# A routed mixture of experts followed by a gated recurrence: x turned by TensorE for six groups, other section sizes, another order of units

### What does this kernel compute?

```python
# layer 0: shared expert + top 2 of 8 routed experts, on every token
shared = silu(xf @ w1) * (xf @ w3) @ w2
s = sigmoid(concat([xf, tf]) @ router_W)              # tf: cond, per sequence
_, topk_idx = top_k(s + router_bias, 2)
gates = s_sel / (s_sel.sum() + 1e-09)
h = gelu(einsum('nc,ech->enh', xf, W1e));  y = einsum('enh,ehc->enc', h, W2e)
routed = einsum('ne,enc->nc', combine, y)
x = x + (shared + routed) / 3
# layer 1: 256 steps, one after the other; z_t is x of step t
def step(h, z_t):
    gate = sigmoid(h @ Wh.T + z_t @ Wz.T + b)
    return tanh(h * (1 - alpha) + gate * z_t)
out = x + hs                                          # hs: h after every step
```

### What was edited?

Four things change together. TensorE transposes the float32 tokens of groups 0 to 5 (eight 128x128 transposes to a group) into PSUM banks, and ScalarE and VectorE write the high and low halves from there; before, all 16 groups were turned by transposing DMAs of the halves. The sections have 12, 12, 12, 12, 12 and 4 tiles instead of 8, 12, 12, 12, 12 and 8. From the fourth section on, the expert units of a section come before its shared units. The routed sums of nine groups go through a spare bank by transposes; before, those of 14 groups did, by float32 products with a scaled identity, and the remaining groups' sums are added by products into the bank of the shared result. The loads of expert weights are issued unit by unit, the first clearing of slots waits for two weight conversions, and the tables of the recurrence's places are redone: the steps whose last matmuls (`STEP`) are placed in unit 152 or later number 22 of 256, instead of 55.

```diff
-SECTIONS = (8, 12, 12, 12, 12, 8)
+SECTIONS = (12, 12, 12, 12, 12, 4)
...
-ORDER = ((SHARED, 0, 0, 8), (SHARED, 1, 0, 4), (EXPERT, 0, 0, 12), (SHARED, 1, 4, 12), (EXPERT, 1, 0, 16),
-         (SHARED, 2, 0, 12), (EXPERT, 2, 0, 16), (SHARED, 3, 0, 12), (EXPERT, 3, 0, 16),
-         (SHARED, 4, 0, 12), (EXPERT, 4, 0, 16), (EXPERT, 5, 0, 12), (SHARED, 5, 0, 8))
+ORDER = ((SHARED, 0, 0, 12), (SHARED, 1, 0, 4), (EXPERT, 0, 0, 16), (SHARED, 1, 4, 12), (EXPERT, 1, 0, 16),
+         (SHARED, 2, 0, 8), (EXPERT, 2, 0, 16), (SHARED, 2, 8, 12), (EXPERT, 3, 0, 16), (SHARED, 3, 0, 12),
+         (EXPERT, 4, 0, 16), (SHARED, 4, 0, 12), (EXPERT, 5, 0, 8), (SHARED, 5, 0, 4))
...
-AHEAD = [FIRST_SHARED[_q] < FIRST_PAIR[section_of(_q * GROUP)] for _q in range(N_GROUPS)]
+AHEAD = [_q < TILE0[3] // GROUP for _q in range(N_GROUPS)]
 FINISH = [FIRST_SHARED[_q] + GROUP for _q in range(N_GROUPS)]
-for _q, _u in zip(range(14), (27, 31, 51, 54, 57, 79, 82, 85, 107, 110, 113, 137, 140, 143)):
+for _q, _u in enumerate((36, 39, 42, 60, 62, 65, 83, 86, 89)):
     FINISH[_q] = _u
 SUM_AT = {_q: [FINISH[_q] + 2, FINISH[_q] + 3] for _q in range(N_GROUPS) if AHEAD[_q]}
 
...
-HOME = [0, 1, 2, 3, None] + [(_q - 1) % 4 for _q in range(5, N_GROUPS)]
-PLACE = [0, 1, 2, 3, 4, 0, 1, 2, 5, 3, 4, 0, 1, 2, 5, 3]
-PREP_UNIT = dict(zip(range(N_GROUPS), (-1, -1, -1, -1, 3, 18, 22, 27, 44, 52, 54, 72, 80, 82, 100, 108)))
-LOGITS_UNIT = [1, 10, 31, 58, 86, 114]
-RANKS_AFTER = [3, 3, 4, 4, 4, 4]
+PREP_UNIT = dict(zip(range(N_GROUPS), (-1, -1, 1, 3, 16, 17, 20, 30, 31, 40, 52, 53, 76, 78, 85, 106)))
+LOGITS_UNIT = [2, 9, 34, 56, 90, 112]
+RANKS_AFTER = [3, 3, 3, 4, 4, 4]
 NEXT_LEAD = 5
...
 SCATTER_AT = [[_f + _j * _a // _b for _j in range(_n)] for _n, _f, _a, _b in zip(
-    SECTIONS, (6, 16, 38, 64, 92, 120), (1, 1, 1, 1, 1, 1), (2, 2, 1, 1, 1, 1))]
+    SECTIONS, (7, 17, 39, 63, 96, 118), (1, 1, 1, 1, 2, 1), (2, 1, 1, 1, 3, 1))]
 GATHER_AT = [[_f + _j * _a // _b for _j in range(_n)] for _n, _f, _a, _b in zip(
-    SECTIONS, (24, 48, 76, 104, 133, 144), (1, 1, 1, 1, 3, 1), (2, 2, 2, 2, 4, 2))]
+    SECTIONS, (32, 56, 80, 100, 128, 148), (1, 1, 1, 1, 1, 1), (2, 2, 2, 2, 2, 2))]
...
PE_AT = {
...
-    (151, 16): ((FILL, 52), (FILL, 53), (HIGH, 200), (STEP, 200),), (153, 1): ((HIGH, 201),),
...
+    (152, 6): ((STEP, 235),), (153, 3): ((HIGH, 236),), (153, 4): ((STEP, 236),),
...
         def turned(eng, q):
 
-            eng.wait_ge(s_xs[q % NXP], (q // NXP + 1) * (16 * GROUP))
+            if q < N_TURN:
+                eng.wait_ge(s_xslo, KC * (q + 1))
+            else:
+                eng.wait_ge(s_xs[q % NXP], len(range(q, N_TURN - 1, -NXP)) * (16 * GROUP))
+
+        def tokens_free(eng, q):
+
+            eng.wait_ge(s_xlo, 2 * q + 2)
+            if q < N_TURN:
+                eng.wait_ge(s_turnx, q + 1)
+
+        def turn_banks(q):
+
+            return y_ps if q == 1 else gate_ps
...
-        CONV_SLOT = [-1, -1, 0, 1, 2, 4, 6, 7, 8, 9, 10]
-        N_FIRST = 4
+        CONV_SLOT = [-1, -1, 0, 2, 4, 6, 8, 9, 10, 11, 13]
+        TURN_UNIT = {2: 1, 3: 3, 4: 5, 5: 7}
+        N_TURN = TILE0[2] // GROUP
...
             def prepare(at):
-                for q in range(N_FIRST, N_GROUPS):
+                for q in range(NXT, N_GROUPS):
                     for i in range(2):
                         if PREP_UNIT[q] + i == at:
-                            turn_x(q, (2 * i, 2 * i + 1))
+                            if q >= N_TURN:
+                                turn_x(q, (2 * i, 2 * i + 1))
                             if i == 1 and q + NXT < N_GROUPS:
                                 load_x(q + NXT)
...
-            turn_x(0)
             for n in range(N_ACT_LOADS, NSTAGE):
                 load_weight(n)
-            turn_x(1)
-            load_weight(NSTAGE)
-            load_weight(NSTAGE + 1)
-            turn_x(2)
-            load_weight(NSTAGE + 2)
-            turn_x(3)
-            for q in range(NXT, N_FIRST):
-                load_x(q + NXT)
...
-            for q in range(NXT):
-                turned(pool, q)
+            pool.wait_ge(s_conv, N_ACT_LOADS)
...
+            def turn_high(q):
+
+                act.wait_ge(s_turnx, q + 1)
+                for k in range(KC):
+                    nc.scalar.activation(xs[:, q, 0, k, :], turn_banks(q)[k][:], ACT.Copy, scale=0.5).then_inc(s_xshi, 1)
+
...
+            def turn_low(q):
+
+                for k in range(KC):
+                    dve.wait_ge(s_xshi, KC * q + k + 1)
+                    dve.scalar_tensor_tensor(xs[:, q, 1, k, :], turn_banks(q)[k][:], 0.5, xs[:, q, 0, k, :],
+                                             ALU.mult, ALU.subtract).then_inc(s_xslo, 1)
...
-                dve.scalar_tensor_tensor(part, by_token(spare), HALVED, part,
+                dve.scalar_tensor_tensor(part, by_token(spare), 0.5, part,
                                          ALU.mult, ALU.add).then_inc(s_z, 1)
...
                     if kc == 0:
                         pe.wait_ge(s_r, q * GROUP + j + 1)
-                    last = mm(spare[:, j * P:(j + 1) * P], r_sum[:, j, kc * P:(kc + 1) * P], ident_keep[:], True, True)
+                    last = pe.transpose(spare[:, j * P:(j + 1) * P], r_sum[:, j, kc * P:(kc + 1) * P], ident[:])
                 last.then_inc(s_half if kc == 0 else s_y, 1)
...
+                for q in TURN_UNIT:
+                    if u.i == TURN_UNIT[q]:
+                        turn_tokens(q)
...
+            def turn_tokens(q):
+
+                pe.wait_ge(s_x[q % NXT], (q // NXT + 1) * 16)
+                if q > 1:
+                    pe.wait_ge(s_xslo, KC * q)
+                for k in range(KC):
+                    for j in range(GROUP):
+                        last = pe.transpose(turn_banks(q)[k][:, j * P:(j + 1) * P], x_tok[:, q % NXT, j, k * P:(k + 1) * P],
+                                            ident[:])
+                last.then_inc(s_turnx, 1)
...
+            turn_tokens(0)
+            turn_tokens(1)
```

More of the change, by code:

```diff
@@ L107 @@
[L107 to L111, removed]
@@ new lines @@
+    (52, 3): ((STEP, 22),), (52, 10): ((HIGH, 23),), (52, 11): ((STEP, 23),),
+    (53, 1): ((FILL, 8), (FILL, 9), (HIGH, 24), (STEP, 24),), (53, 8): ((HIGH, 25),), (53, 9): ((STEP, 25),),
+    (54, 3): ((HIGH, 26),), (54, 4): ((STEP, 26),), (54, 11): ((HIGH, 27),), (54, 12): ((STEP, 27),),
+    (55, 5): ((HIGH, 28),), (55, 6): ((STEP, 28),), (55, 12): ((HIGH, 29), (STEP, 29),), (56, 2): ((HIGH, 30),),
+    (56, 4): ((STEP, 30),), (56, 15): ((HIGH, 31),), (56, 16): ((STEP, 31),),
+    (56, 18): ((FILL, 10), (FILL, 11), (HIGH, 32), (STEP, 32),), (56, 29): ((HIGH, 33),), (56, 30): ((STEP, 33),),
@@ new lines @@
+    (103, 14): ((STEP, 127),), (103, 16): ((FILL, 34), (FILL, 35), (HIGH, 128), (STEP, 128),),
+    (104, 3): ((HIGH, 129),), (104, 4): ((STEP, 129),), (104, 10): ((HIGH, 130),), (104, 11): ((STEP, 130),),
+    (104, 18): ((HIGH, 131),), (105, 1): ((STEP, 131),), (105, 7): ((HIGH, 132),), (105, 8): ((STEP, 132),),
+    (105, 13): ((HIGH, 133),), (105, 14): ((STEP, 133),), (105, 20): ((HIGH, 134), (STEP, 134),),
+    (105, 23): ((HIGH, 135),), (106, 1): ((STEP, 135),),
+    (106, 12): ((FILL, 36), (FILL, 37), (HIGH, 136), (STEP, 136),), (106, 19): ((HIGH, 137),),
@@ new lines @@
+    (107, 2): ((STEP, 137),), (107, 8): ((HIGH, 138),), (107, 9): ((STEP, 138),), (107, 16): ((HIGH, 139),),
+    (107, 17): ((STEP, 139),), (108, 6): ((HIGH, 140),), (108, 7): ((STEP, 140),),
+    (108, 13): ((HIGH, 141), (STEP, 141),), (109, 2): ((HIGH, 142),), (109, 3): ((STEP, 142),),
+    (109, 9): ((HIGH, 143),), (109, 10): ((STEP, 143),),
+    (109, 14): ((FILL, 38), (FILL, 39), (HIGH, 144), (STEP, 144),), (109, 20): ((HIGH, 145), (STEP, 145),),
+    (109, 23): ((HIGH, 146),), (110, 1): ((STEP, 146),), (110, 8): ((HIGH, 147),), (110, 10): ((STEP, 147),),
@@ new lines @@
+    (115, 2): ((HIGH, 158),), (115, 3): ((STEP, 158),), (115, 9): ((HIGH, 159),), (115, 11): ((STEP, 159),),
+    (116, 1): ((FILL, 42), (FILL, 43), (HIGH, 160), (STEP, 160),), (116, 11): ((HIGH, 161),),
+    (116, 12): ((STEP, 161),), (117, 5): ((HIGH, 162),), (117, 6): ((STEP, 162),), (118, 1): ((HIGH, 163),),
+    (118, 2): ((STEP, 163),), (118, 9): ((HIGH, 164),), (118, 10): ((STEP, 164),),
+    (118, 12): ((HIGH, 165), (STEP, 165),), (119, 1): ((HIGH, 166),), (119, 2): ((STEP, 166),),
+    (119, 8): ((HIGH, 167),), (119, 9): ((STEP, 167),),
@@ new lines @@
+    (119, 11): ((FILL, 44), (FILL, 45), (HIGH, 168), (STEP, 168),), (120, 4): ((HIGH, 169),),
+    (120, 5): ((STEP, 169),), (120, 12): ((HIGH, 170),), (121, 1): ((STEP, 170),), (121, 7): ((HIGH, 171),),
+    (121, 8): ((STEP, 171),), (121, 12): ((HIGH, 172),), (121, 13): ((STEP, 172),),
+    (122, 6): ((HIGH, 173), (STEP, 173),), (122, 12): ((HIGH, 174),), (123, 1): ((STEP, 174),),
+    (123, 7): ((HIGH, 175),), (123, 8): ((STEP, 175),),
+    (123, 10): ((FILL, 46), (FILL, 47), (HIGH, 176), (STEP, 176),), (124, 4): ((HIGH, 177),),
@@ new lines @@
```

(181 more changed lines are left out.)

507 lines of the change are left out of this document (198 added, 309 removed), and 6 rows, old and new, of the table OUT_AT.

### What does the profiler show before the change?

How to read it: one execution, slowest core, us unless ns; L and a number is a source line. 1 busy time by engine, 2 the same in 40 slices (tenths; PEclk the granted TensorE clock), 3 DMA queues, 4 the chain that set the end, 5 groups by cost and what they waited for, 6 DMA issues and landing times.

```text
span 1046.9 us, 23962 instructions
## 1 busy us (share of the span) xinstructions
PE 786.3 (75%) x8642; PEld 542.4 (52%) x8642; DVE 550.8 (53%) x1998; ACT 462.7 (44%) x1329; POOL 267.3 (26%) x285
## 2 busy tenths in 40 slices
PE   2696848788784998778699878689879686984553
PEld 1343724467541667664357665346768474553332
DVE  3473504476432687455388545368645165764444
ACT  3452414265541455454256446136547243543333
POOL 0051363302346002335300433700230534100000
PEclk9996959899987999899799889889999799886565
DMA  9977645625563525465362555530567763100000
GB/s 202 269 194 231 152 151 176 147 52 144 147 171 111 126 43 127 137 150 179 96 103 57 152 140 153 149 69 12 127 147 160 175 178 115 52 22 21 12 21 21
DMA packets 180179, 127.99 MB, mean 122 GB/s; under 512 B 132418, under 2 KB 160868, under 8 KB 180068
## 3 DMA queue, kind: packets, MB, share of 16 engines
q1 hardware_dynamic: 164132, 82.35, 33.2%
q0 software_dynamic: 14384, 41.96, 13.1%
q10 hardware_dynamic: 1552, 2.15, 0.9%
HBM read 39.90 MB, written 55.84 MB: 91 GB/s over the span
## 4 chain that ended last, share of the span: by engine, by line
PE 42%; another core or an unknown queue 15%; DVE 15%; ACT 13%; issue 8%; DMA 4%; SPq 2%; POOL 0%; DVEq 0%; ACTq 0%; POOLq 0%
PE bank L1613 41%; ACT hs_high L1150 3%; DVE pre L1438 3%; DVE taken L1435 2%; ACT th L1142 2%; SPq L861 2%; DVE hid_low L1384 1%; PE bank L1809 1%; DMA xe<-x_slots_even 1%; DMA xs<-x_parts 1%; ACT hid_high L1095 1%; DVE full L1377 1%; ACT full L1091 1%; ACT full L1111 1%
## 5 line engine op out<-in xcount | busy, mean ns | idle before, releaser
L1613 PE MATMUL bank<-xe,w1e_high 128*128 128x128 f16 x1360 | 224.4, 225 | 23.7 <-issue 15.5
L1613 PE MATMUL bank<-xs,w_high 128*128 128x512 f16 x512 | 180.4, 406 | 68.8 <-ACT full L1111 29.9
L1613 PE MATMUL bank<-hs_high,gwt_high 128*128 128x32 f16 x1024 | 81.1, 181 | 107.4 <-ACT hs_high L1150 102.7
L1384 DVE TENSOR_TENSOR hid_low<-full,hid_high 128x512 f16<-128x512 f32 (+1 forms) x152 | 103.1, 678 | 98.9 <-ACT hid_high L1095 66.1
L1613 PE MATMUL bank<-xe,w1e_low 128*128 128x128 f16 x680 | 150.1, 225 | 6.1 <-issue 6.1
L1142 ACT ACTIVATE th<-bank 128x64 f32<-128x64 f32 x256 | 56.7, 222 | 205.4 <-PE bank L1613 159.9
L1613 PEld LDWEIGHTS bank<-hs_high,gwt_high 128*128 128x128 f16 x1024 | 65.6, 100 | 144.6 <-ACT hs_high L1150 136.1
L1435 DVE SCALAR_TENSOR_TENSOR taken<-th,zq 128x64 f32<-128x64 f32 x256 | 57.5, 225 | 157.2 <-ACT th L1142 147.3
L1613 PEld LDWEIGHTS bank<-xe,w1e_high 128*128 x1360 | 118.9, 100 | 40.0 <-issue 28.3
L1613 PEld LDWEIGHTS bank<-xs,w_high 128*128 128x128 f16 x512 | 51.7, 102 | 132.4 <-issue 52.6
L1000 POOL TENSOR_TENSOR fence_pool<-zero 128x1 f32<-128x1 f32 x12 | 2.8, 231 | 423.3 <-issue 261.8
(11 more groups left out here) (155 smaller groups left out, 1806.1 us busy)
## 6 DMA issues: line engine op xcount, KB each, us to landing
y_slots_even<-y_pair SPq DMA_DIRECT2D x41, 256.0 KB
y_slots_odd<-y_pair SPq DMA_DIRECT2D x41, 256.0 KB
x_res<-in_x_dram SPq DMA_DIRECT2D x16, 512.0 KB
out_dram<-o_tok SPq DMA_DIRECT2D x32, 256.0 KB
x_tok<-in_x_dram SPq DMA_DIRECT2D x14, 512.0 KB
x_slots_odd<-zeros POOLq DMA_DIRECT2D x1, 4096.0 KB, 15.3
x_slots_even<-zeros POOLq DMA_DIRECT2D x1, 3072.0 KB, 14.6
y_got<-in_L_cond_W1e_dram SPq DMA_DIRECT2D x4, 512.0 KB, 5.1
```

Source lines behind the costliest of these rows:

```text
L1384: dve.tensor_tensor(hid[1][:, u.i % NR, some], full32[:, u.i % 2, some], hid[0][:, u.i % NR, some], ALU.subtract).then_inc(s_lo, 1)
L1613: return pe.matmul(out_ap, w, mov, start=start, stop=stop, skip_group_check=True)
```

### How long did it take before?

| | us |
|---|---|
| median of 3 runs | 1046.42 |
| lowest and highest | 1042.44 and 1047.05 |
| the profiled execution's own time | 1048.66 |
| its span in the profile | 1046.9 |
| TensorE busy in the span | 786.3 (75%) |
| VectorE busy | 550.8 (53%) |
| ScalarE busy | 462.7 (44%) |
| mean granted clock of TensorE | 0.876 of full |

### What happened to the run time?

Run time went down by 3.1%.

The changed kernel takes 1013.76 us (median of 10 runs, 1008.74 to 1017.32) against 1046.74 us for the kernel before (10 runs): ratio 0.9685, 95% interval 0.9656 to 0.9714, so 33 us less. Its profiled span is 1012.1 us against 1046.9.

The account below looks back on a forecast made before the run. Transposing DMAs of x bound the start, TensorE's work the middle, the recurrence's three-engine loop the end. Steps 27, start 9 and silu waits 2 sum to 38 us: 1046.4 - 38 = 1008 us, 985 to 1028 in 8 of 10 cases.

Parts of the forecast that it names:

- The steps' term: Drain: 33 steps move between expert and shared products, each saving 1.81 - 0.69 - 0.29 = 0.83 us, 27 us in all.
- The start's term: Kernel start: with group 0 turned on TensorE, the first product comes at an estimated 12 us, not 21.34; 9 us saved.
- the rest of the first 150 us: After the first product: fewer transposing DMAs gain a few us, the 48 added transposes cost about as much.
- The silu waits: Turns to shared units: TensorE's 21.0 us of waits for silu may shrink with the new order; 2 us counted.
- way to end slower: Pairs-first sections: late gatherings stall all engines, 8.8 us at six places, giving 1061 us; chance of slower 0.05.

### Why was the prediction right, and where its terms were not?

**The main cause.** The change takes 33 us off because 33 of the recurrence's 256 steps leave the drain, where nothing else runs, and stand between expert and shared products. With these steps alone put back into the drain, and everything else as changed, the kernel took 1050.0 us against 1050.4 for the kernel before: ratio 1.000 (0.9966 to 1.0035). A moved step cost 1.92 us in the drain and about 0.9 us between products. The new sections and order are not only a cost here, since they bring the inputs earlier: the gathers for steps 224 to 239 have all been issued by 847.6 us, before by 895.8. How many steps could have moved in the old order was not tried.

**The steps' term: right in kind, too small.** The prediction took a bare step at 1.81 us, one between products at 0.69 of TensorE's work and 0.29 of waiting, and gave the moved steps 33 x 0.83 = 27 us. Measured, they are worth 33 to 34 us. In the drain, products that prepare the next eight steps and the transposes of the output stand in the same loop (the step at 992.49 us, with four such transposes, takes 2.65), so that a step costs 1.92 there and not 1.81; between products it cost 0.89 to 0.94 and not 0.98. The prediction put the whole saving down to waiting that products cover. That is half of it: TensorE issues the same products for a moved step in either place, but they kept it busy 34.1 / 33 = 1.03 us a step in the drain, at a mean granted clock of 0.61 of full, and 17.4 / 33 = 0.53 us between products, at 0.89 to 0.90. A product that prepares steps (128x256) took 421 ns in the drain and 273 ns between products (medians). How much of the difference is the clock, and how much that products overlap in a full stretch, was not separated. The 0.29 us of waiting was read a little high, too: 7.3 of the 58.1 us lie after 921.9 us, in the drain.

**The start's term: right in kind, too small.** The prediction saw the first product come 9 us earlier, let the rest of the first 150 us cancel (a few us gained with fewer transposing DMAs, as much lost to the 48 added transposes), and counted 9. The first product came 4.7 us earlier (21.34 to 16.65), held by a converted weight for 6.61 us. But turning four groups on TensorE in the kernel before, with the first product waiting for one weight instead of two, took 14.5 us off (ratio 0.9861, 0.9815 to 0.9908). The transposing DMAs had also held up the load of group 4 behind them in the same queue, where it was issued at 46.52 us, right after the last of them; ScalarE waited 11.49 us for it in its fixed order, and TensorE 8.19 us for ScalarE. The prediction let the rest of the start cancel where these 8.19 us were to be gained.

**The silu waits: 2 us counted, and the name of a wait misread.** The prediction left 2 of 21.0 us for waits for the silu at the turns to shared units. In the changed kernel 2.4 us of them are left, but that is no gain of its own: the longest, 11.1 us, began in a stretch in which GpSimd issued gathers (318.9 to 333.7 us), and in such stretches TensorE of the changed kernel stands too, under other names in the list. With plain loads in place of the gathers and the old order, the kernel before waits 4.5 us for the silu, 3.3 at most. A wait is named after what ended it; most of these were long because of the gathers.

**The term that was missing.** Steps (33) and start (14.5) would make 47.5 us. The rest of the change, new section sizes, new order, routed sums and two more groups turned on TensorE, gives about 14.5 of it back: with the steps put back, the earlier start bought nothing. The prediction had stalls like these as its way to end slower, put down to gathers that come late, but in its sum they stood at zero. Most of the loss lies where GpSimd issues gathers. Of two kernels with the early start and 55 steps in the drain, the one with new sections and order is 11.2 us later at its last silu, and 8.7 of these are TensorE idle in such stretches (64.8 against 56.1). In the changed kernel, with its steps moved, TensorE is idle there 72.0 us, in the kernel before 49.3. The reading is this: before, the recurrence stood still during four of these stretches (pauses of 47 to 63 us at four section borders), so that only products could be held up; now the steps run through them, and a held-up step stops three engines: a tanh started 14.5 us after the products it needs. With the gathers replaced by plain loads in both kernels, which leaves all waits and the order as they are, the changed kernel took 904.6 us and the kernel before 958.7, a gap of 54 us instead of 33.

**The total came near by luck in part.** The forecast of 38 us less and the measured 33 lie 5 us apart because errors cancel: the steps' term was 6 us too small, the start's 5.5, and the rest, forecast at 2 us gained, lost about 14.5.

**The routed sums by transposes** are cheaper for TensorE, by little. A product with the scaled identity stands in the trace as two instructions (256 for 128 products), a transpose as one (72 for 72):

```profile
L1613 PE MATMUL bank<-ident_keep,r_sum x256: 270/275/582, 186.0 to 934.0; 128*128 128x128 f32 x128
```

```profile
L1795 PE MATMUL bank<-ident,r_sum x72: 270/273/477, 217.2 to 563.5; 128*128 128x128 f32 x72
```

An instruction of either kind takes 273 to 275 ns (medians) and in a row starts 0.11 us after the one before it, so the 72 instructions saved are an estimated 72 x 0.11 = 8 us of TensorE's work. The Trainium skill ("Perfetto Trace Analysis", section "Transposes") advises transposes over ordinary products for this; the trace agrees, with half the instructions. What this is worth in the kernel's time was not tried alone.

**What stays open.** The changed kernel with its steps put back was not run with plain loads, so that the 14.5 us themselves are put down to the gathers by idle time and by the gap of 54 us, not by a run of their own. The plain loads are also issued faster (0.54 against 0.96 us) and their rows are used sooner (the first sum over them starts 16.7 us after the first load, 30.1 us after the first gather), so the runs with plain loads do not say how much of the 109 and 90 us is the issuing of gathers and how much is rows that come sooner. For the stall of 14.5 us the rows are not the cause, as its tanh waits for none; by what path indirect DMAs hold the engines up was not tried. How the 14.5 us divide between section sizes and order was not tried either.

### What carries over to other kernels?

Where a serial chain runs beside bulk work, count how many of its links are left when the bulk ends: moving a link under the bulk was worth about 1.0 us here, half of its 1.92 us, and it carried the whole gain. Read the start not at the first instruction alone but at every engine's waits in the first 60 us, since a queue that is full of one kind of DMA delays loads that stand behind it. Before steps of a tight loop are placed across a stretch of indirect DMAs, look at what all engines do in such a stretch: here the new sections and order took back about 14.5 of 47.5 us, most of it there, and plain loads in place of the gathers (of other rows, so no replacement) took 90 to 109 us off.

### What did the hardware show that was not expected?

While a row of indirect gathers is issued (128 rows each, one every 1.26 us, 0.957 us of GpSimd), other engines can stand that wait for neither its rows nor GpSimd: TensorE, ScalarE and VectorE together stood for 14.5 us, and with plain loads in place of the gathers TensorE's waits without a visible cause, in the middle of the kernel, fell from 52.6 to 4.0 us. In that stall the semaphore of the step's last product was raised 14.7 us after the product's recorded end. VectorE's own operations were not longer in that kernel (0.225 us for the step's first operation, as before); they started late. The Trainium skill ("DMA: Bandwidth & Descriptors", section "SWDGE vs HWDGE vs iDMA") says that DMAs issued from GpSimd have their descriptors computed there in software; the trace agrees in that both kinds of load occupy GpSimd, a gather for 0.957 us and a plain load of the same bytes for 0.544. That other engines stand because of the gathers is shown by the runs with plain loads.
